# Relative rows padded by 127 columns on each side before the skewed read-back

## What was changed

The relative values of a query are stored as a row of 511 columns in place of 257: 127 columns ahead of them, set to zero once, and 127 behind them, filled by GpSimd for each half with the row's last value. The skewed read starts at column 127 and has a stride of 510 columns in place of 256; its rows no longer hold neighbouring rows' values. The three trimming operations and the matrix `inside` go. The store waits for GpSimd's fill (`rel_padded`) in place of ScalarE's copy, and VectorE waits for the band load itself. Where the band reaches right of the window it now holds the last value over the left edge's, so the first and second scores use `kl` for one tile more and `kr` for one less.

```diff
+PAD = P - 1
+RW = NREL + 2 * PAD
...
-        rel = sb("rel", [P, 2, NT_B, NREL])
+        rel = sb("rel", [P, 2, NT_B, RW])
...
-                sp.wait_ge(rel_copied, NT_B * g + (x + 1) * HALF + 1)
+                sp.wait_ge(rel_padded, 2 * g + x + 2)
...
-                skewed = bass.AP(flat.tensor, flat.offset, [[2 * P, P], [P * NREL, HALF], [1, 3 * P]])
+                skewed = bass.AP(flat.tensor, flat.offset + PAD, [[RW - 1, P], [P * RW, HALF], [1, 3 * P]])
...
+            pool.memset(rel[:, :, :, 0:PAD], 0.0).then_inc(rel_padded, 1)
...
-            def trim(g, x):
+            def pad(g, x):
 
                 own = slice(x * HALF, (x + 1) * HALF)
-                last, first = band[:, g % NSL, own, 2 * P:3 * P], band[:, g % NSL, own, 0:P]
-                pool.wait_ge(band_loaded[g % 2][x], 16 * (g // 2) + 16)
-                pool.tensor_tensor(last, last, rel[:, g % 2, own, NREL - 1:NREL].broadcast_to([P, HALF, P]), ALU.subtract)\
-                    .then_inc(band_step, 1)
-                pool.affine_select(out=first, in_=first, compare_op=ALU.is_ge, fill=0.0, base=0,
-                                   pattern=[[0, HALF], [1, P]], channel_multiplier=-1).then_inc(band_step, 1)
-                pool.wait_ge(band_step, 2 * (2 * g + x) + 1)
-                pool.tensor_tensor(last, last, inside[:, :].unsqueeze(1).broadcast_to([P, HALF, P]), ALU.mult)\
-                    .then_inc(band_ready, 1)
+                pool.wait_ge(rel_copied, NT_B * g + (x + 1) * HALF + 1)
+                pool.tensor_copy(rel[:, g % 2, own, PAD + NREL:RW], rel[:, g % 2, own, PAD + NREL - 1:PAD + NREL].broadcast_to([P, HALF, PAD]))\
+                    .then_inc(rel_padded, 1)
...
-                edge = (t + 1) * P
+                edge = (t + 2) * P
...
-                    cut = min(max(t * P, lo), hi)
+                    cut = min(max((t - 1) * P, lo), hi)
...
-                if k % HALF == 0:
-                    act.wait_ge(band_ready, 2 * g + 1 + k // HALF)
-                act.activation(rel[:, s2, k, :], ps[:, rel_bank(g, k), 0:NREL], ACT.Copy).then_inc(rel_copied, 1)
+                if k % HALF == 0 and g >= 2:
+                    act.wait_ge(band_loaded[g % 2][k // HALF], 16 * (g // 2))
+                act.activation(rel[:, s2, k, PAD:PAD + NREL], ps[:, rel_bank(g, k), 0:NREL], ACT.Copy).then_inc(rel_copied, 1)
...
-                    dve.wait_ge(band_ready, 2 * g + 5 + t // HALF)
+                    dve.wait_ge(band_loaded[g % 2][t // HALF], 16 * (g // 2) + 16)
```

More of the change, by code:

```diff
@@ L1226, in relative_attention @@
         outT = sb("outT", [P, CH])
-        inside = sb("inside", [P, P])
-        inside_set = sem("inside")
+        vhead_set, rel_padded = sem("vhead"), sem("rel_padded")
         fold_set = sem("fold")
@@ L1232, in relative_attention @@
         band_loaded = [[sem(f"band{s}{x}") for x in "ab"] for s in range(2)]
-        rel_ready, rel_copied, rel_stored, band_step, band_ready = (sem(x) for x in ("rel", "relc", "rels", "bstep", "bready"))
+        rel_ready, rel_copied, rel_stored = (sem(x) for x in ("rel", "relc", "rels"))
         s1_ready, maxed, dstep = sem("s1"), sem("maxed"), sem("dstep")
@@ L1394, in _ @@
                 pool.memset(seen[:, kind, tiles], LOWEST).then_inc(lowest_set, 1)
[L1395 to L1404, removed]
+            pool.memset(rel[:, :, :, 0:PAD], 0.0).then_inc(rel_padded, 1)
+            pool.memset(vhead[:, :, :, :], 0.0).then_inc(vhead_set, 1)
+            pool.wait_ge(vhead_set, 1)
+            pool.memset(vhead[:, :, :, HD:HD + 1], 1.0).then_inc(vhead_set, 1)
+            pool.wait_ge(vhead_set, 2)
             pool.tensor_tensor(fold[:, :], T["ident"][:, 0:2 * VW], T["ident"][:, 2 * VW:4 * VW], ALU.add).then_inc(fold_set, 1)
@@ L1440, in _ @@
                 for x in range(2):
-                    trim(g, x)
-            trim(3, 0)
+                    pad(g, x)
+            pad(3, 0)
             def body(g, q, live):
@@ L1447, in body @@
                 if live(3):
-                    trim(g + 3, 1)
+                    pad(g + 3, 1)
                 if live(4):
-                    trim(g + 4, 0)
+                    pad(g + 4, 0)
             stages(body)
@@ L2246, in build @@
         dram = {"qk": scratch("qk_parts", [3, NP3, NB, P, SEQ], BF16), "table": scratch("table_parts", [NP3, HD + 1, NREL], BF16),
-                "const": scratch("const_rows", [3, NP3, SEQ], BF16), "rel": scratch("rel_rows", [2, NT_B, P * NREL], F32)}
+                "const": scratch("const_rows", [3, NP3, SEQ], BF16), "rel": scratch("rel_rows", [2, NT_B, P * RW], F32)}
         dram["h_rows"] = scratch("h_rows", [TOK, D], F32)
```

## The program it belongs to

```python
offsets = jnp.clip(idx[None, :] - idx[:, None], -w, w) + w      # w = 128
rp = jnp.einsum('bhik,rk->bhir', q, Wr) + br                    # 257 relative values for each query
pos = jnp.take_along_axis(rp, jnp.broadcast_to(offsets, (b, h, s, s)), axis=-1)
attn = jax.nn.softmax(content + pos, axis=-1)
out = jnp.einsum('bhij,bhjk->bhik', attn, v)
```

## The kernel as it stood

| what | before |
|---|---|
| time, median of 3 | 1578.92 us (1578.31 to 1582.41) |
| profiled execution, its own time | 1575.77 us |
| its span | 1574.0 us |
| busy: PE, DVE, ACT, POOL | 1361.2, 1097.8, 959.5, 610.5 us |
| first and last band load issued | 873.8 and 1389.6 us |
| 1100 to 1200 us: busy PE, DVE, ACT, POOL | 95.05, 73.44, 66.44, 34.57 us |
| 1100 to 1200 us: granted TensorE clock, DMA share, DMA rate | 1.00, 0.61, 185 GB/s |
| one round, from one `store_rel(g+3, 1)` issued to the next | 1100.77 to 1117.34 us |
| trimming of one half, its three operations | 1.05, 0.63, 1.27 us |
| 1000 to 1300 us: TensorE waits for the load of the row maxima | 9.1 us before weight loads, 6.8 us before matmuls |
| `rel_rows` store, `l_band` load | 514 KB and 768 KB each, 64 of either |

### Its profile

How to read it: one execution, slowest core, us unless ns; L and a number is a source line. 1 busy time by engine, 2 the same in 40 slices (tenths; PEclk the granted TensorE clock), 3 DMA queues, 4 the chain that set the end, 5 groups by cost and what they waited for, 6 DMA issues and landing times. The chain is left out here.

```text
span 1574.0 us, 23743 instructions
## 1 busy us (share of the span) xinstructions
PE 1361.2 (86%) x7927; PEld 770.1 (49%) x7927; DVE 1097.8 (70%) x1964; ACT 959.5 (61%) x1792; POOL 610.5 (39%) x527
## 2 busy tenths in 40 slices
PE   6868898868889858999986389999999999998597
PEld 5334444324444444555554145545454555544596
DVE  1799999589999735565646577777776777771433
ACT  3877777587777425545534356666665666665353
POOL 1288887059888301000003233333333333320263
PEclk8869999969999979999997579999998999999698
DMA  2055553025555000000002765665665565630574
GB/s 62 5 171 193 190 183 121 15 87 193 182 186 187 28 20 12 1 1 1 1 1 77 249 199 179 190 185 177 194 195 164 188 196 174 186 98 1 160 215 147
DMA packets 122179, 197.25 MB, mean 125 GB/s; under 512 B 16371, under 2 KB 91488, under 8 KB 121931
## 3 DMA queue, kind: packets, MB, share of 16 engines
q1 hardware_dynamic: 120363, 192.64, 38.0%
q0 software_dynamic: 1696, 3.09, 0.9%
HBM read 152.99 MB, written 42.30 MB: 124 GB/s over the span
## 5 line engine op out<-in xcount | busy, mean ns | idle before, releaser
L1656 ACT ACTIVATE l_probT<-ps 128x1024 f32<-128x1024 f32 x256 | 260.6, 1021 | 104.3 <-PE ps L1520 103.2
L390 POOL TENSOR_TENSOR m_flat<-m_du,m_brow 128x1024 f32<-128x1024 f32 x128 | 302.5, 2373 | 47.7 <-DVE m_hs L710 44.1
L710 DVE TENSOR_TENSOR_SCAN m_hs<-ps,m_flat 128x1024 f32<-128x1024 f32 x128 | 292.0, 2282 | 0.0
L1430 POOL TENSOR_TENSOR l_band<-l_band,l_rel 128x512 f32<-128x512 f32 x64 | 67.0, 1047 | 348.5 <-DMA l_band<-rel_rows 348.5
L1763 DVE TENSOR_REDUCE l_seen<-ps 128x1 f32<-128x128 f32 (+2 forms) x192 | 119.6, 623 | 104.3 <-PE ps L1491 104.3
L620 ACT ACTIVATE ps<-m_delta,m_rate 128x1024 f32<-128x1024 f32 x128 | 143.3, 1120 | 78.9 <-DVE m_hs L710 78.3
L630 ACT ACTIVATE m_turned<-ps,m_c_cols 128x128 f32<-128x128 f32 x512 | 144.0, 362 | 13.5 <-PE ps L481 13.0
L1765 DVE TENSOR_REDUCE l_seen<-ps 128x1 f32<-128x768 f32 (+2 forms) x192 | 118.6, 618 | 40.6 <-PE ps L1491 31.9
L493 PE MATMUL ps<-m_work,ident 128*128 128x512 f32 x256 | 145.6, 651 | 0.0
L1531 PE MATMUL ps<-l_probT,l_vhead 128*32 128x512 f32 x1024 | 138.1, 612 | 5.4 <-ACT l_probT L1656 1.3
L1769 DVE CUSTOM_DVE_ANT_0 l_junk<-ps,l_band 128x384 f32<-128x384 f32 (+1 forms) x256 | 131.8, 515 | 0.0
(11 more groups left out here) (279 smaller groups left out, 2563.0 us busy)
## 6 DMA issues: line engine op xcount, KB each, us to landing
m_brow<-b_rows SPq DMA_DIRECT2D x128, 512.0 KB, 3.7
l_band<-rel_rows SPq DMA_DIRECT2D x64, 768.0 KB, 5.6
rel_rows<-l_rel SPq DMA_DIRECT2D x64, 514.0 KB, 6.0
e_w<-in_w SPq DMA_DIRECT2D x23, 512.0 KB, 4.8
qk_parts<-l_band SPq DMA_DIRECT2D x18, 256.0 KB, 4.6
l_qs<-qk_parts SPq DMA_DIRECT2D x96, 48.0 KB
l_kl<-qk_parts SPq DMA_DIRECT2D x96, 48.0 KB
l_kr<-qk_parts SPq DMA_DIRECT2D x96, 48.0 KB
```

What stands on the lines that cost most here:

```text
L390: pool.tensor_tensor(drive[:, g % RING, :], du[:, m, b * SEQ:(b + 1) * SEQ], brow[:, g % RING, :], ALU.mult)\
L710: dve.tensor_tensor_scan(hs[:, g % 3, :], ps[:, pair:pair + 2, :].rearrange("p a t -> p (a t)"), drive[:, g % RING, :], 0.0, ALU.mult, ALU ...
L1656: act.activation(probT[:, t % NPB, :].rearrange("p (c t) -> p c t", t=CH), ps[:, bank:bank + 2, :], ACT.Exp)\
```

## On the chip

Change in run time: +9.2%.

The changed kernel took 1723.92 us (1720.37 to 1729.02, 4 runs) against 1578.62 us for the kernel before in the same comparison: 1.092 times as long, 95% interval 1.0892 to 1.0947. The forecast of slower was right; the time lies above the stated range.

The account below looks back on a forecast made before the run. SyncE's in-order queue, waiting for its own stores, was taken to bound the loop together with TensorE. Stores 3.2 us a round less 0.6 slack, times 28, add 73 us; start nets nothing: 1652 us, range 1605 to 1690.

Parts of the forecast that it names:

- The forecast of slower: Whole kernel: slower was given a chance of 0.88, within 0.3% 0.07, faster 0.05.
- That SyncE's queue has little slack and carries the cost: Relative attention loop: SyncE's queue sets the pace together with TensorE, waiting for its stores, with some 0.6 us slack a round.
- That bytes cost by a rate of 267 GB/s, eased by larger packets at an equal count, 1.6 us a store: SyncE's two stores a round: 508 KB more on each costs 1.3 to 1.9 us, likeliest 1.6, so 3.2 us a round.
- the prediction's own sum: Relative attention loop: 3.2 us a round for stores, less 0.6 of slack, is 2.6 us, times 28 is 73 us.
- 2 us taken as fixed: First wait of a round, 1282 KB in 6.8 us: 2 us assumed independent of bytes, leaving 267 GB/s.
- That the start costs nothing, since the trimming gives back what the first stores take: Start, at the first band: first stores add about 2 us, and removing the trimming gives them back.
- That the trimming lies off the path, and that the fill is hidden: GpSimd: removed trimming, about 3 us a half, pays only at the first band; the pad copy, about 1 us, is hidden.
- The rival, that a store costs by its packets, whose number stays the same: SyncE's stores: packets stay at 512, landing as early as before, about 1572 us; faster in all was given 0.05.

## Afterwards

### Why the prediction was partly right, and too low

**The main cause.** The changed kernel stores its relative rows as 2044 bytes in place of 1028, at addresses 2044 bytes apart. Such a store landed after 9.7 us (median of all) in place of 6.0, and SyncE's queue stands still twice a round until its own store has landed: 11.8 us a round in place of 6.5. The mean round went from 16.57 to 20.70 us, 128 us over the loop, and the start took 17 us more. Two runs show the two parts of this. With the band loads put later in the queue, all bytes kept, no wait for a store was left, the mean round was 17.66 us and the kernel took 1627.1 us. With rows of 2048 bytes at multiples of 2048, the store landed after 7.3 us and the kernel took 1640.9 us. Either alone gives back over half of the 145 us; both together were not tried. What the rows of 2044 bytes cost beyond their bytes falls on one of the round's two stores, that of tiles 4 to 7, issued 0.5 us behind a band load and ahead of the keys' loads: from its issue to the next band load went 10.3 us, and 7.7 with rows of 2048 bytes; for the other store it was 7.0 us either way.

**That SyncE's queue has little slack and carries the cost: right.** The slack was put at 0.6 us a round. Afterwards the queue waited for nothing but stores (164.6 us in 300) and, for 1.7 us, TensorE; its issues took the rest, as many us a round as before. Putting the band loads later in the kernel before brought 0.35 us a round (1566.9 us in place of 1575.2) and left TensorE busy for 297 of 300 us, so there the queue and TensorE were nearly tied.

**That bytes cost by a rate of 267 GB/s, eased by larger packets at an equal count, 1.6 us a store: this is the step that failed.** It put 3.2 us of waits on a round; measured were 11.8 - 6.5 = 5.3. Put into the prediction's own sum this gives (5.3 - 0.6) x 28 = 132 us for the loop, close to the 128 measured, so it is this term that was too small and not the path. The 267 GB/s rested on 2 us taken as fixed, which no row gave, and on a stretch where the rows were short. The growth isn't one of bytes alone. With 254 KB added to a store (1536 bytes a row) the round grew by 0.54 us over a kernel of the same layout that wrote only the 1028 bytes; with the next 254 KB it grew by 2.59 us. With 2 KB more still, but rows of 2048 bytes, the waits were 144.3 us in 16.5 rounds, 8.7 a round: 2.2 more than before, less than the 3.2 forecast. So for rows of 2048 bytes the estimate was too high, and what it left out, the price of rows of 2044 bytes, is 3.1 us a round. Uneven addresses alone don't explain it: the rows of 1536 bytes began at uneven addresses too and landed after 7.3 us, like those of 2048.

The Trainium skill has a rule that bears on this, in "DMA: Bandwidth & Descriptors", section "How a descriptor splits into AXI transactions": a transaction that reads must begin at a multiple of 256 bytes, so a descriptor that doesn't start on one fetches bytes ahead of it that nobody uses. As an estimate from that page, fewer than 256 unused bytes on 2044 are at most an eighth more. The direction agrees, 9.7 us against 7.3, but the landing grew by a third, more than such bytes can give, and the median packet took 84 ns with rows of 2044 and of 2048 bytes alike (the mean 96 and 86). The trace shows the growth as a tail instead. In the last 3 us of the slow stores (tiles 4 to 7, mean of 14) only about a quarter of the 16 DMA engines' time was used, against 0.85 with rows of 2048 bytes, while each packet took 89 ns against 86. So in this tail it is not slow packets but few engines that still have any. What leaves the work so uneven stays open: the row's length or its addresses, in DRAM or in SBUF, and the other transfers in flight, for the run with rows of 2048 bytes changed length and addresses together.

**That the start costs nothing, since the trimming gives back what the first stores take: wrong by 17 us.** The first two stores go out together, 2 MB, and two of the first band loads wait for both. After the change it took 11.9 us from their issue to these band loads:

```profile
869.29 0.94 SPq L1300 DMA_DIRECT2D rel_rows<-l_rel  x2
...
881.18 0.94 SPq L1311 DMA_DIRECT2D l_band<-rel_rows  x2
```

Before it took 6.8 us:

```profile
866.99 0.94 SPq L1299 DMA_DIRECT2D rel_rows<-l_rel  x2
...
873.83 0.93 SPq L1310 DMA_DIRECT2D l_band<-rel_rows  x2
```

With rows of 2048 bytes it took 8.8 us, and the whole start had only 7.3 us more than before, so over half of its 17 us goes with the rows of 2044 bytes as well.

**That the trimming lies off the path, and that the fill is hidden: right in the main.** GpSimd lost 142 us of busy time, and no gain shows in the round. In the changed kernel the queue did not wait for the fill; with the store shortened to the old 1028 bytes it did, for 13.4 us in 17 rounds, hardly more than the 10.6 us in 18 rounds that it had waited for ScalarE before. A remainder is not explained: with the new layout but only the old 1028 bytes written, a round was still 1.0 us longer than before (1616.6 us in all). Its waits for stores were 7.6 us a round in place of 6.5, so it lies in the landing. Whether the rows' distance or the read's stride of 2040 bytes makes it was not told apart.

**The rival, that a store costs by its packets, whose number stays the same: it fell.** 120363 packets went through the queue in both kernels, and the store landed 3.7 us later. It would have given 1572 us.

**A suspicion that the clock or the row maxima were the cause: it fell.** In the changed kernel TensorE idles about 4.5 us in every second round for the row maxima, and its granted clock then drops from 1.00 to 0.50. With the maxima loaded by another engine's queue these waits were gone, and the kernel took 1748.2 us, more than the 1723.9 of the changed one, with TensorE waiting for queries instead.

### What to carry to other kernels

Before lengthening a transfer, look at what the issuing queue does until it lands: where it waits for its own store ahead of further issues, each us of landing is a us of the loop, even though the transfer and the work it replaces both looked off the path. Don't price such a transfer by its bytes alone: try rows of a round size and distance as well (here one more column saved 83 us), and look at the stores one by one, as a median over all of them hid that only one of two paid. And put an issue that doesn't depend on the store between the store and the wait: here that was worth 97 us with all bytes kept, and 8 us in the kernel that had no problem yet.

### What the runs showed of the hardware

- Rows of 2048 bytes at multiples of 2048 in DRAM landed in 7.3 us for 1024 KB, rows of 2044 bytes at multiples of 2044 in 9.7 us for 1022 KB (medians of 64), with the same number of packets. The difference is in the stores issued 0.5 us behind a load of 768 KB (10.3 us to the next band load against 7.7); in those issued 3.4 us behind one there was none (7.0 us in both).
- Rows of 1536 bytes, 2044 bytes apart and so at uneven addresses, landed in 7.3 us for 768 KB.
- The late part of a slow store ran at 32 to 61 GB/s and a DMA share of about 0.2, where the store with rows of 2048 bytes ran at 283 GB/s up to the end. A packet took 84 ns at the median in both.
- TensorE's granted clock fell from 1.00 to 0.50 behind an idle time of 4.5 us. From 948 to 1539 us the rounds alternated between a mean granted clock of 1.00 and one of 0.66 to 0.76.
- With a 6 KB load issued by ScalarE's queue in place of SyncE's, the stores landed in 10.3 us in place of 9.7; the cause is open.
